# Test-time-training attention beside a gated feed-forward: the logit gradient as (p x a) - p x s on GpSimd in place of (a - s) x p on VectorE

## Chip, cores and metric

The kernel runs on the eight NeuronCores of one Trainium2 chip, one row of the batch on each core, with no exchange between them. The time is that of the slowest core, in microseconds of the device. Each core has five engines that run their own queues and meet through semaphores: PE (TensorE), VectorE (DVE), ScalarE (ACT), GpSimd (POOL) and SyncE (SP). Every queue runs in order: an instruction that waits holds all behind it.

## What is computed

For x of 1024 tokens by 128 on each core, the output is x plus an attention whose weights are updated chunk by chunk, plus a feed-forward of eight experts whose gates come from a top-p router. The attention has 16 heads of width 64 and 16 chunks of 64 tokens. Of its step over chunks this matters:

```
p_q = softmax(q_i W_in);   o = p_q W_out
p   = softmax(k_i W_in)
a   = einsum('bDhd,bnhd->bnhD', W_out, v_i)
s   = sum(p * a, over D)
g_z = -(p * a - p * s)
grad_in  = einsum('bnhd,bnhD->bDhd', k_i, g_z)
grad_out = einsum('bnhD,bnhd->bDhd', -p, v_i)
W_in  = w_i * W_in  - l_i * grad_in
W_out = w_o * W_out - l_o * grad_out
```

## The kernel before

The attention is cut into 64 units, one for each chunk and quad of heads (four heads, as two pairs). The kernel walks over 66 slots, and each engine has its own program with the same loop over slots. In slot r stand the softmax of unit r, the products a, kv and p_tok of unit r - 1, and the gradient and state update of unit r - 2. The order within a slot is written out by hand. The last chunk's four units do not learn, so the learning part runs for 60 units.

The names: z_ps holds the logits of q and k, nmax their negated maxima (L1036), ez the exponentials (L531), esum and erec their sums and reciprocals (L1080, L1084), pz the normalised probabilities, made on GpSimd (L439). TensorE transposes the k part of pz (pT, L827), ScalarE copies it to SBUF as p_tok (L560). a_ps is the product a in PSUM. tensor_tensor_reduce on VectorE (L1058) multiplies a by p_tok into pa_tok and sums it into s_tok, two instructions for the two heads and two reads of the accumulator. g_tok, the gradient of the logits, is made by two scalar_tensor_tensor (L1075) from a, s and p. kv (L1051) holds k and v in token order, scaled by the learning rates. TensorE forms the gradients grad from kv with p_tok and g_tok, VectorE adds them to states (L1070) after GpSimd has decayed states (L430). Attend (twice in eight slots) multiplies pz by out_map into b_y and waits for p_ready of the unit before it.

The rest of TensorE's slot is filler: projections of q, k and v for the next 256 tokens (slots 3 to 50), one `up` and one `down` product of an expert per slot, more at the end. The weights are split into a high and a low part; the low parts w_lo of the experts are made on GpSimd in slots 1 to 8 (L402). GpSimd also does three links of the router's chain of gates in slots 4 and 29 (L410, L413, L415). VectorE's small work of layernorm and gates (prob at L962, xn at L906) is set into slots by tables. qkT (L988) is the silu of q and k on VectorE.

VectorE's queue in a slot is: nmax, add of an expert's product (L1003), kv, pa_tok and s_tok, states, g_tok, esum, small work, erec, and then qkT where there is one. GpSimd's is: decay, pz, then w_lo or gates. The semaphores that the change touches: s_ready (s_tok and pa_tok done), g_ready (g_tok done), grad_mm (gradient products done).

Of the kernel before, what the change touches and what calls it, by code (L numbers as in the profile page):

```python
# [11 lines left out]
P = 128  # L12
CHUNK = 64
# [6 lines left out]
def build(nc, x, wqT, wkT, wvT, w1, w2, b2, front_pack, row_pack, state_pack, woT, out):  # L20
# [24 lines left out]
    with ctx:  # L45
        def sb(name, shape, dt=F32):
            return ctx.enter_context(nc.sbuf_tensor(name, shape, dt))
# [4 lines left out]
        def sem(name):  # L52
            return ctx.enter_context(nc.semaphore(name))
# [68 lines left out]
        erec = sb("erec", [P, 2, 4])  # L122
        pz = sb("pz", [P, 2, QUADS, 4, CHUNK])
        p_tok = sb("p_tok", [P, 2, 2, CHUNK])
        pa_tok = sb("pa_tok", [P, 2, CHUNK])
        g_tok = sb("g_tok", [P, 2, 2, CHUNK])
        s_tok = sb("s_tok", [P, 2, 2])
        kv = sb("kv", [P, 2, 2, 2, CHUNK])
# [14 lines left out]
        a_ps = b_ag[:, :, 0:CHUNK]  # L143
# [58 lines left out]
        a_mm = sem("a_mm")  # L202
        pT_mm = sem("pT_mm")
        p_tok_ready = sem("p_tok_ready")
        kv_mm = sem("kv_mm")
        kv_ready = sem("kv_ready")
        s_ready = sem("s_ready")
        g_ready = sem("g_ready")
        decayed = sem("decayed")
        grad_mm = sem("grad_mm")  # L210
# [97 lines left out]
        def live(r):  # L308
            return 0 <= r < UNITS
# [13 lines left out]
        def learns(r):  # L323
            return 0 <= r < LEARNERS
# [8 lines left out]
        def halves():  # L333
            return [(h, half_of(h)) for h in range(2)]
# [51 lines left out]
        @block.gpsimd  # L386
        def _(eng):
            eng.memset(minus_half[:], -0.5).then_inc(consts_set, 1)
            eng.memset(b2_s[:], 0.0).then_inc(zeros_set, 1)
            eng.memset(gateT[:], 0.0).then_inc(zeros_set, 1)  # L390
            eng.wait_ge(consts_set, 1)

            def guess_rstd(g):

                eng.wait_ge(ln_chain, g * LN_LINKS + 4)
                eng.tensor_tensor(rstd[:], var_eps[:], minus_half[:], ALU.pow).then_inc(rstd_guess, 1)

            def split_lo(n):

                _, parts = SPLIT[n]  # L400
                eng.wait_ge(hi_ready, n + 1)
                eng.tensor_tensor(parts[1], raw(n), parts[0].bitcast(F32), ALU.subtract)\  # L402
                    .then_inc(lo_rest_ready, 1)

            def gates(g, n):

                eng.wait_ge(gate_chain, g * GATE_LINKS + n)
                if n == 6:

                    op = eng.tensor_tensor(eq[:].rearrange("p t i j -> p t (i j)"), eq[:].rearrange("p t i j -> p t (i j)"),  # L410
                                           tri_s.unsqueeze(1).broadcast_to([P, GT, E * E]), ALU.mult)
                if n == 7:
                    op = eng.tensor_tensor(gt[:], gt[:], eq[:], ALU.add)  # L413
                if n == 8:
                    op = eng.tensor_tensor(eq[:], gt[:], prob[:].unsqueeze(2).broadcast_to([P, GT, E, E]), ALU.mult)  # L415
                op.then_inc(gate_chain, 1)

            guess_rstd(0)
            for n in range(VECTOR_SPLITS, QKV_SPLITS - 1):
                split_lo(n)  # L420

            for slot in range(SLOTS):
                if learns(r := slot - 1):

                    step, c, k, _, _ = unit_of(r)
                    bs = slice(2 * k, 2 * k + 2)
                    if c == 0 and k == 0 and step % 2 == 0:
                        eng.wait_ge(rates_ready, step // 2 + 1)
                    eng.wait_ge(a_mm, r + 1)
                    eng.tensor_tensor(states[:, 0:2, bs], states[:, 0:2, bs],  # L430
                                      wd_s[:, :, bs, step * SC + c].unsqueeze(3).broadcast_to([P, 2, 2, CHUNK]),
                                      ALU.mult).then_inc(decayed, 1)
                if live(r := slot):

                    eng.wait_ge(erec_ready, r + 1)

                    if r >= 2 * QUADS:
                        eng.wait_ge(attn_mm, attended(r))
                    eng.tensor_tensor(pz[:, r // QUADS % 2, r % QUADS], ez[:, r % 2], erec[:, r % 2].unsqueeze(2).broadcast_to([P, 4, CHUNK]),  # L439
                                      ALU.mult).then_inc(p_ready, 1)  # L440
                if slot in POOL_GATES_SLOT:
                    for n in POOL_GATE_LINKS:
                        gates(POOL_GATES_SLOT.index(slot), n)
                if slot == 0:
                    split_lo(QKV_SPLITS - 1)
                if 1 <= slot <= E:
                    split_lo(QKV_SPLITS + slot - 1)
                if slot == GUESS_SLOT:
                    guess_rstd(1)
# [155 lines left out]
        def _(eng):  # L605
# [158 lines left out]
            for slot in range(SLOTS):  # L764
# [20 lines left out]
                if learns(r := slot - 1):  # L785

                    step, c, k, _, _ = unit_of(r)
                    if step:
                        eng.wait_ge(vT_ready, (step - 1) * PAIRS + 2 * k + 2)
                    else:  # L790
                        eng.wait_ge(first_vT_ready, k + 1)
                    if r >= 1:
                        eng.wait_ge(g_ready, r)
                        eng.wait_ge(kv_ready, r)
                        eng.wait_ge(p_tok_ready, r)
                    else:
                        eng.wait_ge(xnT_copied, 2)
                    if r >= 2:
                        eng.wait_ge(state_ready, r - 1)
                    for b in range(2):  # L800
                        for s, rows in halves():
                            op = mm(a_ps[half_of(b), s ^ b], vT[rows, step % 2, k, c, b], w_outT[rows, 2 * k + (s ^ b)])
                    op.then_inc(a_mm, 1)
                if learns(r := slot - 2):

                    eng.wait_ge(p_tok_ready, r + 1)
                    eng.wait_ge(kv_ready, r + 1)
                    if not learns(r + 1):
                        eng.wait_ge(state_ready, r)
                        eng.wait_ge(g_ready, r + 1)  # L810
                    for which, rhs in ((1, p_tok), (0, g_tok)):
                        if which == 0:
                            eng.wait_ge(g_ready, r + 1)
                        for b, rows in halves():
                            for s in range(2):
                                op = mm(grad_ps[half_of(s), s ^ b, which], kv[rows, r % 2, which, s], rhs[rows, r % 2, s ^ b])
                    op.then_inc(grad_mm, 1)
# [52 lines left out]
        def _(eng):  # L870
# [161 lines left out]
            for slot in range(SLOTS):  # L1032
# [10 lines left out]
                if learns(r := slot - 1):  # L1043

                    step, c, k, _, _ = unit_of(r)
                    eng.wait_ge(kv_mm, r + 1)
                    if c == 0 and k == 0 and step % 2 == 0:
                        eng.wait_ge(rates_ready, step // 2 + 1)
                    if r >= 2:
                        eng.wait_ge(grad_mm, r - 1)  # L1050
                    eng.tensor_tensor(kv[:, r % 2].rearrange("p a s d -> p (a s) d"),  # L1051
                                      kv_ps.rearrange("p (a d) -> p a d", d=CHUNK),
                                      lr_s[:, k, :, step * SC + c].unsqueeze(2).broadcast_to([P, 4, CHUNK]),
                                      ALU.mult).then_inc(kv_ready, 1)

                    eng.wait_ge(p_tok_ready, r + 1)
                    for h in range(2):
                        op = eng.tensor_tensor_reduce(out=pa_tok[:, h], in0=a_ps[:, h], in1=p_tok[:, r % 2, h], scale=1.0,  # L1058
                                                      scalar=0.0, op0=ALU.mult, op1=ALU.add,
                                                      accum_out=s_tok[:, r % 2, h:h + 1])  # L1060
                    op.then_inc(s_ready, 1)
                if learns(r := slot - 2):
# [5 lines left out]
                        eng.wait_ge(p_tok_ready, r + 2)  # L1068
                    blocks = states[:, :, 2 * k:2 * k + 2]
                    eng.tensor_tensor(blocks, blocks, grad_ps.rearrange("p h i d -> p i h d"), ALU.add).then_inc(state_ready, 1)  # L1070
                if learns(r := slot - 1):

                    eng.wait_ge(s_ready, r + 1)
                    for h in range(2):
                        op = eng.scalar_tensor_tensor(g_tok[:, r % 2, h], a_ps[:, h], s_tok[:, r % 2, h:h + 1],  # L1075
                                                      p_tok[:, r % 2, h], ALU.subtract, ALU.mult)
                    op.then_inc(g_ready, 1)
                if live(r := slot):
                    eng.wait_ge(exp_ready, r + 1)
                    eng.tensor_reduce(esum[:, r % 2], ez[:, r % 2], AX.X, ALU.add).then_inc(esum_ready, 1)  # L1080
# [74 lines left out]
```

## Time and profile before

| | |
|---|---|
| median of 3 runs | 281.0 us (280.98 to 281.87) |
| the profiled execution | 281.75 us |
| its slowest core's span (core 5) | 279.7 us |
| spans of the eight cores | 276.3 to 279.7 us |
| TensorE busy | 263.2 us, 94% |
| VectorE busy | 206.0 us, 74% |
| ScalarE busy | 177.6 us, 63% |
| GpSimd busy | 100.0 us, 36% |

The span is from the first to the last instruction of core 5; 2.05 us of the profiled execution lie around it. Starts are counted from the start of the span. A row of the timeline gives start, duration, engine, line, operation, tile written and tiles read, and in brackets the idle time of the engine before it with what ended it. The granted clock of TensorE was 1.00 on this core over nearly the whole span. Matmuls overlap each other, so an end of a matmul row can lie after the start of the next.

### The profile page before, as it was taken

The page shows a single profiled execution, that of the slowest core. Times are in us where ns is not written, and L with a number is a line of the kernel's source. Part 1 is how long each engine was busy: PE and PEld are TensorE (multiplying, and loading weights), DVE is VectorE, ACT ScalarE, POOL GpSimd, SP SyncE. Part 2 cuts the span into 40 slices and gives each one's busy share as a digit, 9 for nine tenths or more (in the row PEclk, how much of TensorE's full clock was granted, in tenths as well). Part 3 has the DMA queues.
Part 4 walks back from the last instruction along what each step waited for, and adds up shares of the span by engine and source line. Part 5 has one row for each costly group of instructions (what it writes and reads, how often), then busy time and mean ns, then how long its engine had stood idle before and what let it go on. Part 6 is the DMA issues. An engine that isn't in the chain of part 4 may idle for free.

```text
span 279.7 us, 10916 instructions; the slowest of 8 cores (276.3 to 279.7 us)
## 1 busy us (share of the span) xinstructions
PE 263.2 (94%) x4168; PEld 239.1 (85%) x4168; DVE 206.0 (74%) x850; ACT 177.6 (63%) x606; POOL 100.0 (36%) x152
## 2 busy tenths in 40 slices
PE   3789587999999999999999999999999999999996
PEld 2558576899999889999989989999999998989995
DVE  2644788869877988768789778778878788778642
ACT  2465767766775686556766666566656666566661
POOL 2432458555333232322344233223333234224200
PEclk9999999999999999999999999999999999999999
DMA  6998001300000000000000000000000000000000
GB/s 175 216 299 246 2 2 43 81 33 1 7 2 2 4 2 19 4 2 4 2 2 2 5 2 12 12 4 4 2 2 2 4 2 22 4 4 2 2 2 19
DMA packets 7874, 8.80 MB, mean 31 GB/s; under 512 B 2632, under 2 KB 4880, under 8 KB 7824
## 3 DMA queue, kind: packets, MB, share of 16 engines
q1 hardware_dynamic: 7600, 7.87, 10.6%
q8 instruction: 34, 0.56, 0.8%
q10 hardware_dynamic: 224, 0.24, 0.3%
q14 instruction: 16, 0.13, 0.2%
HBM read 7.59 MB, written 0.52 MB: 29 GB/s over the span
## 4 chain that ended last, share of the span: by engine, by line
PE 81%; DVE 6%; issue 4%; SPq 3%; DMA 3%; POOL 1%; ACT 1%; POOLq 0%; DVEq 0%
PE b_exp L607 20%; PE b_up L607 14%; PE b_zm L607 12%; PE b_proj L607 11%; PE b_y L607 8%; PE b_ag L607 6%; PE b_ag L823 5%; DMA wo_s<-in_woT 3%; PE b_ag L827 2%; PE b_ag L824 2%; SPq L361 2%; POOL pz L439 1%; SPq L351 1%; DVE g_tok L1075 1%; DVE nmax L1036 1%
## 5 line engine op out<-in xcount | busy, mean ns | idle before, releaser
L531 ACT ACTIVATE ez<-b_zm,nmax 128x64 f32<-128x64 f32 x256 | 66.8, 320 | 64.8 <-DVE nmax L1036 64.8
L439 POOL TENSOR_TENSOR pz<-ez,erec 128x256 f32<-128x256 f32 x64 | 39.5, 617 | 140.9 <-DVE erec L1084 140.9
L607 PE MATMUL b_exp<-w_s,hbuf 128*128 128x128 f32 x504 | 66.8, 275 | 0.0
L607 PEld LDWEIGHTS b_exp<-w_s,hbuf 128*128 128x128 f32 x504 | 61.6, 191 | 0.3 <-issue 0.2
L525 ACT ACTIVATE hbuf<-b_up,front_s 128x256 f32<-128x256 f32 x112 | 48.5, 501 | 1.4 <-PE b_up L607 1.3
L1036 DVE TENSOR_REDUCE nmax<-b_zm 128x4 f32<-128x256 f32 x64 | 27.1, 423 | 29.2 <-PE b_zm L607 29.0
L430 POOL TENSOR_TENSOR states<-states,rates 128x256 f32<-128x256 f32 x60 | 37.4, 624 | 14.5 <-PE b_ag L607 11.5
L1051 DVE TENSOR_TENSOR kv<-b_ag,rates 128x256 f32<-128x256 f32 x60 | 25.4, 424 | 18.2 <-PE b_ag L824 16.2
L607 PE MATMUL b_zm<-wo_s,states 64*64 64x128 f32 x512 | 29.0, 297 | 4.8 <-DVE qkT L988 3.4
L607 PE MATMUL b_up<-xnT_hi,w_hi 128*128 128x256 f32 x112 | 32.4, 290 | 0.0
L607 PE MATMUL b_up<-xnT_hi,w_lo 128*128 128x256 f32 x112 | 31.5, 281 | 0.0
L607 PE MATMUL b_up<-xnT_lo,w_hi 128*128 128x256 f32 x112 | 31.3, 279 | 0.0
L1075 DVE SCALAR_TENSOR_TENSOR g_tok<-b_ag,s_tok,p_tok 128x64 f32<-128x64 f32 x120 | 28.2, 276 | 0.0
L1080 DVE TENSOR_REDUCE esum<-ez 128x4 f32<-128x256 f32 x64 | 26.2, 409 | 2.3 <-ACT ez L531 2.3
L568 ACT ACTIVATE out_map<-b_zm 128x256 f32<-128x256 f32 x64 | 26.0, 406 | 0.0
L560 ACT ACTIVATE p_tok<-b_ag 128x128 f32<-128x128 f32 x60 | 16.7, 279 | 14.4 <-PE b_ag L827 14.4
L607 PE MATMUL b_zm<-qkT,states 64*64 64x128 f32 x512 | 25.8, 271 | 0.0
L1058 DVE CUSTOM_DVE_ANT_0 pa_tok<-b_ag,p_tok 128x64 f32<-128x64 f32 x120 | 22.2, 222 | 4.8 <-ACT p_tok L560 2.1
L1070 DVE TENSOR_TENSOR states<-states,b_ag 128x256 f32<-128x256 f32 x60 | 25.0, 416 | 0.1
L607 PEld LDWEIGHTS b_zm<-wo_s,states 64*64 64x64 f32 x512 | 13.5, 132 | 12.7 <-DVE qkT L988 3.8
L1003 DVE SCALAR_TENSOR_TENSOR res<-b_exp,gate,res 128x128 f32<-128x128 f32 x63 | 21.6, 343 | 2.9 <-PE b_exp L607 2.8
L607 PEld LDWEIGHTS b_up<-xnT_hi,w_hi 128*128 128x128 f32 x112 | 21.2, 189 | 1.3 <-issue 1.2
(152 smaller groups left out, 615.9 us busy)
## 6 DMA issues: line engine op xcount, KB each, us to landing
raw_ring<-in_w SPq DMA_DIRECT2D x6, 256.0 KB, 2.8
res<-in_x SPq DMA_DIRECT2D x2, 256.0 KB, 4.0
qkT<-in_wqT SPq DMA_DIRECT2D x2, 256.0 KB, 5.5
qkT<-in_wkT SPq DMA_DIRECT2D x2, 256.0 KB, 5.4
qkT<-in_wvT SPq DMA_DIRECT2D x2, 256.0 KB, 6.7
states<-in_state_pack SPq DMA_DIRECT2D x8, 64.0 KB, 5.4
wo_s<-in_woT SPq DMA_DIRECT2D x1, 512.0 KB, 7.4
qkT<-in_w SPq DMA_DIRECT2D x2, 256.0 KB, 8.0
```

Source lines behind the costliest of these rows:

```text
L430: eng.tensor_tensor(states[:, 0:2, bs], states[:, 0:2, bs], wd_s[:, :, bs, step * SC + c].unsqueeze(3).broadcast_to([P, 2, 2, CHUNK]), ALU ...
L439: eng.tensor_tensor(pz[:, r // QUADS % 2, r % QUADS], ez[:, r % 2], erec[:, r % 2].unsqueeze(2).broadcast_to([P, 4, CHUNK]), ALU.mult).the ...
L525: op = eng.activation(hbuf[:, e % 2, ft], up_bank(i)[:, n * TOK:(n + 1) * TOK], ACT.Relu, bias=b1_s[:, e * FT + ft:e * FT + ft + 1])
L531: return eng.activation(ez[:, r % 2, n], z_ps[:, n % 2, n // 2], ACT.Exp, bias=nmax[:, r % 2, n:n + 1])
L568: eng.activation(out_map[:, odd, 2 * k:2 * k + 2], map_ps, ACT.Copy).then_inc(map_ready, 1)
L607: return eng.matmul(o, a, b, start=start, stop=stop, **kw)
L1036: eng.tensor_reduce(nmax[:, r % 2].rearrange("p (a b) -> p b a", b=2), z_ps, AX.X, ALU.max, negate=True)\
L1051: eng.tensor_tensor(kv[:, r % 2].rearrange("p a s d -> p (a s) d"), kv_ps.rearrange("p (a d) -> p a d", d=CHUNK), lr_s[:, k, :, step * SC ...
L1058: op = eng.tensor_tensor_reduce(out=pa_tok[:, h], in0=a_ps[:, h], in1=p_tok[:, r % 2, h], scale=1.0, scalar=0.0, op0=ALU.mult, op1=ALU.add ...
L1070: eng.tensor_tensor(blocks, blocks, grad_ps.rearrange("p h i d -> p i h d"), ALU.add).then_inc(state_ready, 1)
L1075: op = eng.scalar_tensor_tensor(g_tok[:, r % 2, h], a_ps[:, h], s_tok[:, r % 2, h:h + 1], p_tok[:, r % 2, h], ALU.subtract, ALU.mult)
L1080: eng.tensor_reduce(esum[:, r % 2], ez[:, r % 2], AX.X, ALU.add).then_inc(esum_ready, 1)
```

## The change

GpSimd gets two operations per learning unit between the decay of states and pz. The first multiplies p_tok by s_tok, broadcast over 64 columns, into a new tile ps_tok. The second subtracts ps_tok from pa_tok into g_tok. VectorE's two instructions that made g_tok from a_ps are gone. pa_tok, until now a result that nobody read, gets two buffers, and VectorE waits for g_ready of the unit before last ahead of writing it. TensorE's wait ahead of the a products, which protects a_ps, is for s_ready in place of g_ready.

```diff
-        pa_tok = sb("pa_tok", [P, 2, CHUNK])
+        pa_tok = sb("pa_tok", [P, 2, 2, CHUNK])
+        ps_tok = sb("ps_tok", [P, 2, CHUNK])
...
@@ gpsimd, after the decay @@
+                    if r >= 2:
+                        eng.wait_ge(grad_mm, r - 1)
+                    eng.wait_ge(s_ready, r + 1)
+                    eng.tensor_tensor(ps_tok[:], p_tok[:, r % 2], s_tok[:, r % 2].unsqueeze(2).broadcast_to([P, 2, CHUNK]),
+                                      ALU.mult).then_inc(ps_ready, 1)
+                    eng.wait_ge(ps_ready, r + 1)
+                    eng.tensor_tensor(g_tok[:, r % 2], pa_tok[:, r % 2], ps_tok[:], ALU.subtract).then_inc(g_ready, 1)
@@ tensor, ahead of the a products @@
-                        eng.wait_ge(g_ready, r)
+                        eng.wait_ge(s_ready, r)
@@ tensor, ahead of the gradient products @@
                     if not learns(r + 1):
                         eng.wait_ge(state_ready, r)
-                        eng.wait_ge(g_ready, r + 1)
@@ vector @@
                     eng.wait_ge(p_tok_ready, r + 1)
+                    if r >= 2:
+                        eng.wait_ge(g_ready, r - 1)
                     for h in range(2):
-                        op = eng.tensor_tensor_reduce(out=pa_tok[:, h], in0=a_ps[:, h], in1=p_tok[:, r % 2, h], scale=1.0,
+                        op = eng.tensor_tensor_reduce(out=pa_tok[:, r % 2, h], in0=a_ps[:, h], in1=p_tok[:, r % 2, h], scale=1.0,
...
-                if learns(r := slot - 1):
-
-                    eng.wait_ge(s_ready, r + 1)
-                    for h in range(2):
-                        op = eng.scalar_tensor_tensor(g_tok[:, r % 2, h], a_ps[:, h], s_tok[:, r % 2, h:h + 1],
-                                                      p_tok[:, r % 2, h], ALU.subtract, ALU.mult)
-                    op.then_inc(g_ready, 1)
```

On GpSimd, from the pz of slot 3 to the pz of slot 5 (w_lo is the low part of an expert's weights, the three rows of eq and gt are the gate links, states is the decay), the order before is:

```order
L439 TENSOR_TENSOR pz<-ez,erec 128x256
L402 TENSOR_TENSOR w_lo<-raw_ring,w_hi 128x512
L430 TENSOR_TENSOR states<-states,rates 128x2x128
L439 TENSOR_TENSOR pz<-ez,erec 128x256
L410 TENSOR_TENSOR eq<-eq,front_s 128x256
L413 TENSOR_TENSOR gt<-gt,eq 128x256
L415 TENSOR_TENSOR eq<-gt,prob 128x256
L402 TENSOR_TENSOR w_lo<-raw_ring,w_hi 128x512
L430 TENSOR_TENSOR states<-states,rates 128x2x128
L439 TENSOR_TENSOR pz<-ez,erec 128x256
```

and the same stretch of the changed kernel, from the w_lo on:

```order
L404 TENSOR_TENSOR w_lo<-raw_ring,w_hi 128x512
L432 TENSOR_TENSOR states<-states,rates 128x2x128
L439 TENSOR_TENSOR ps_tok<-p_tok,s_tok 128x128
L442 TENSOR_TENSOR g_tok<-pa_tok,ps_tok 128x128
L449 TENSOR_TENSOR pz<-ez,erec 128x256
L412 TENSOR_TENSOR eq<-eq,front_s 128x256
L415 TENSOR_TENSOR gt<-gt,eq 128x256
L417 TENSOR_TENSOR eq<-gt,prob 128x256
L404 TENSOR_TENSOR w_lo<-raw_ring,w_hi 128x512
L432 TENSOR_TENSOR states<-states,rates 128x2x128
L439 TENSOR_TENSOR ps_tok<-p_tok,s_tok 128x128
L442 TENSOR_TENSOR g_tok<-pa_tok,ps_tok 128x128
```

The two new operations stand between the decay and pz, in every slot that learns.

On VectorE, in a late slot, from nmax on (ISA is the multiply with sum and the read of its accumulator), before:

```order
L1036 TENSOR_REDUCE nmax<-b_zm 128x2x2
L1003 SCALAR_TENSOR_TENSOR res<-b_exp,gate,res 128x128
L1051 TENSOR_TENSOR kv<-b_ag,rates 128x256
L1058 ISA pa_tok,s_tok<-b_ag,p_tok 128x64
L1058 ISA s_tok 128x1
L1058 ISA pa_tok,s_tok<-b_ag,p_tok 128x64
L1058 ISA s_tok 128x1
L1070 TENSOR_TENSOR states<-states,b_ag 128x2x128
L1075 SCALAR_TENSOR_TENSOR g_tok<-b_ag,s_tok,p_tok 128x64 x2
L1080 TENSOR_REDUCE esum<-ez 128x4
L1084 RECIPROCAL erec<-esum 128x4
```

and now:

```order
L1045 TENSOR_REDUCE nmax<-b_zm 128x2x2
L1012 SCALAR_TENSOR_TENSOR res<-b_exp,gate,res 128x128
L1060 TENSOR_TENSOR kv<-b_ag,rates 128x256
L1069 ISA pa_tok,s_tok<-b_ag,p_tok 128x64
L1069 ISA s_tok 128x1
L1069 ISA pa_tok,s_tok<-b_ag,p_tok 128x64
L1069 ISA s_tok 128x1
L1081 TENSOR_TENSOR states<-states,b_ag 128x2x128
L1084 TENSOR_REDUCE esum<-ez 128x4
L1088 RECIPROCAL erec<-esum 128x4
```

The pair of g_tok is gone from between states and esum; the rest keeps its order.

## Rows read from the trace of the kernel before

**Rows 1.** Page, part 1: busy us, share of the span, instructions

```profile
PE 263.2 (94%) x4168; PEld 239.1 (85%) x4168; DVE 206.0 (74%) x850; ACT 177.6 (63%) x606; POOL 100.0 (36%) x152
```

**Rows 2.** Waits by pair: us in total, times, longest us

```profile
PE b_zm L607 <- DVE qkT L988: 3.4, 2, 1.9
...
PE b_ag L827 <- POOL pz L439: 1.0, 3, 0.4
...
PE b_y L607 <- POOL pz L439: 0.9, 3, 0.4
```

**Rows 3.** GpSimd's groups by form: busy us, mean ns; idle before

```profile
L439 POOL TENSOR_TENSOR pz<-ez,erec 128x256 f32<-128x256 f32 x64 | 39.5, 617 | 140.9 <-DVE erec L1084 140.9
...
L402 POOL TENSOR_TENSOR w_lo<-raw_ring,w_hi 128x512 fp32r<-128x512 f32 x6 | 7.7, 1276 | 0.9 <-ACT w_hi L459 0.8
...
L413 POOL TENSOR_TENSOR gt<-gt,eq 128x256 f32<-128x256 f32 x2 | 1.5, 732 | 0.2
```

**Rows 4.** Timeline from 234 us, slot 53 (start us, duration us)

```profile
233.57 0.61 POOL L439 TENSOR_TENSOR pz<-ez,erec 128x256 f32<-128x256 f32 x1 [1.86 <-DVE erec L1084]
...
234.26 0.30 PE L827 MATMUL b_ag<-front_s,pz 128*128 128x128 f32 x1
...
235.26 0.08 DVE L1058 DVE_READ_ACCUMULATOR2_ANT s_tok<- 128x1 f32 x1
235.26 0.42 DVE L1070 TENSOR_TENSOR states<-states,b_ag 128x256 f32<-128x256 f32 x1
...
235.59 0.47 DVE L1075 SCALAR_TENSOR_TENSOR g_tok<-b_ag,s_tok,p_tok 128x64 f32<-128x64 f32 x2
235.97 0.41 DVE L1080 TENSOR_REDUCE esum<-ez 128x4 f32<-128x256 f32 x1
...
236.42 0.18 DVE L1084 RECIPROCAL erec<-esum 128x4 f32<-128x4 f32 x1
...
236.68 0.61 POOL L439 TENSOR_TENSOR pz<-ez,erec 128x256 f32<-128x256 f32 x1 [1.92 <-DVE erec L1084]
...
237.54 0.33 PE L607 MATMUL b_y<-out_map,pz 128*64 128x128 f32 x2 [0.44 <-POOL pz L439]
```

**Rows 5.** Timeline of PE: first matmuls of slots 51, 52 and 61

```profile
226.88 0.45 PE L607 MATMUL b_zm<-wo_s,states 64*64 64x128 f32 x8
229.90 0.45 PE L607 MATMUL b_zm<-wo_s,states 64*64 64x128 f32 x8
...
260.58 0.45 PE L607 MATMUL b_zm<-wo_s,states 64*64 64x128 f32 x8
```

**Rows 6.** Chain that ended last, 207 to 218 us: the two attends

```profile
208.03 1.02 PE b_y L607 x16
...
216.16 1.24 PE b_y L607 x20
```

**Rows 7.** Timeline, 40 to 50 us: slots 3 to 6

```profile
40.98 1.29 POOL L402 TENSOR_TENSOR w_lo<-raw_ring,w_hi 128x512 fp32r<-128x512 f32 x1
...
42.16 0.41 DVE L1070 TENSOR_TENSOR states<-states,b_ag 128x256 f32<-128x256 f32 x1
...
43.58 0.61 POOL L439 TENSOR_TENSOR pz<-ez,erec 128x256 f32<-128x256 f32 x1 [0.73 <-DVE erec L1084]
...
47.69 0.62 POOL L430 TENSOR_TENSOR states<-states,rates 128x256 f32<-128x256 f32 x1
...
48.27 0.62 POOL L439 TENSOR_TENSOR pz<-ez,erec 128x256 f32<-128x256 f32 x1
...
48.99 1.09 PE L607 MATMUL b_y<-out_map,pz 128*64 128x128 f32 x16 [1.18 <-issue]
```

**Rows 8.** Timeline of VectorE and GpSimd: prob (gates) in slots 2 and 28

```profile
35.61 1.27 POOL L402 TENSOR_TENSOR w_lo<-qkT,w_hi 128x512 fp32r<-128x512 f32 x1
35.66 1.27 DVE L962 TENSOR_TENSOR prob<-gexp,grec 128x32 f32<-128x32 f32 x1
...
140.73 0.18 DVE L962 TENSOR_TENSOR prob<-gexp,grec 128x32 f32<-128x32 f32 x1
```

More of the change, by code:

```diff
@@ L204, in build @@
         p_tok_ready = sem("p_tok_ready")
+        ps_ready = sem("ps_ready")
         kv_mm = sem("kv_mm")
```

## The prediction

> **What bounds the kernel now.** I read the page first. TensorE is busy 94% of the span, VectorE 74%, GpSimd 36% [rows 1]. A per-slot saving on VectorE therefore buys nothing by itself; it is worth something only where TensorE waits. The waits grouped by pair come next: after the loads have landed, TensorE's waits are few: 3.4 us for qkT (two waits, slots 2 and 3), 1.0 us in three waits of the pT transpose for pz, 0.9 us in three waits of attend for pz [rows 2]. The reader is to see that pz, made on GpSimd, is the one product of the softmax loop that TensorE waits for.
>
> Then the timeline of one slot with little filler, slot 53 [rows 4]. There is a loop through the engines: pT on PE (234.26), p_tok on ScalarE, pa_tok and s_tok on VectorE (the last read of s_tok ends at 235.34), states (235.26), g_tok (235.59), esum (235.97), erec (ends 236.60), pz on POOL (236.68 to 237.29), and the next pT or attend. From the end of s_tok to the start of pz it takes 236.68 - 235.34 = 1.34 us, and It is the same 1.34 in nearly every slot of the recurrence, early, middle or late. One turn, from the pz of slot 52 at 233.57 to that of slot 53, is 236.68 - 233.57 = 3.11 us [rows 4]. TensorE's own work in such a slot is 3.02 us, the distance of the first two z rows [rows 5]. So in slots 52 to 60, which have neither a projection nor a second `up`, the loop and TensorE nearly tie and the loop is the longer. In the slots before, TensorE has 0.35 us or 0.7 us of projection more, and pz is there in time.
>
> How much of that stage is waiting: z of slot 52 starts at 229.90 and z of slot 61 at 260.58 [rows 5]. Nine slots take 30.68 us. Their own work is 9 x 3.02 = 27.18, and two attends of 1.02 and 1.24 [rows 6], together 29.44. The rest, 1.24 us, is the price of the loop.
>
> **What the change removes.** 120 scalar_tensor_tensor on VectorE, two per slot. They stand between states and esum and take 235.97 - 235.59 = 0.38 us of its queue each slot [rows 4]. esum reads ez, which ScalarE has finished by then. So erec comes 0.38 us earlier and pz could start 1.34 - 0.38 = 0.96 us after s_tok.
>
> **What it adds.** Two operations of 128 elements on GpSimd, ps_tok and g_tok, between the decay and pz. No row has this size. GpSimd takes 732 ns for 256 elements of two full inputs and 1276 ns for 512 [rows 3]: 544 ns per 256 elements, so a fixed part of 188 ns. By that line g_tok (two full inputs) costs 0.19 + 0.27 = 0.46 us. ps_tok reads s_tok as one broadcast value per head; the nearest row is pz, which also has a broadcast input, 617 ns for 256 [rows 3]. With the same fixed part: 0.19 + 0.43/2 = 0.40 us. The bounds: half the price of the 256-element rows (0.31 and 0.37 us) and the whole price (0.62 and 0.73). I take 0.40 and 0.46, since the two full-input rows give the slope. Each has a wait on a fresh semaphore, 0.08 us as from erec to pz (236.60 to 236.68) [rows 4]; from one ready GpSimd operation to the next there is no gap, rather 0.04 us of overlap (47.69 + 0.62 against 48.27) [rows 7]. So g_tok ends, and pz may start, at s_tok + 0.08 + 0.40 + 0.08 + 0.46 - 0.04 = 0.98 us. That is a tie with VectorE's 0.96. Behind ps_tok's wait for s_ready only pz is queued in a steady slot, and pz would wait for erec as long anyway.
>
> **g_tok's reader.** PE's grad for this g_tok stands in the next slot, after z and a. Before, g_tok ends 235.59 + 0.47 = 236.06; now it would end at 235.34 + 1.02 = 236.36, and its matmuls come behind the 16 of z and map and the 8 of a in the slot whose predecessor's z began 3 us earlier. I book nothing at these prices; at the upper bounds (0.49 us more) it is about a tie. The a matmuls now wait for s_ready, which is long there, and the one dropped wait of the last slot is repeated by the loop below it: nothing.
>
> **Late slots (52 to 60).** The turn falls from 3.11 to 2.75 us, under TensorE's 3.02. TensorE becomes the bound. Of the 1.24 us I keep 0.1 for the attend whose wait is 0.44, 0.36 of which goes [rows 4]: gain 1.1 us.
>
> **Middle.** Of the three attend waits [rows 2] two belong to the late slots; the third, 0.24 us in slot 30, goes: gain 0.24 us. The other slots have pz early already.
>
> **Early slots.** Two things happen. First, z of slots 2 and 3 waits for qkT at the end of VectorE's queue, in which g_tok stands: 2 x 0.38 = 0.8 us earlier. Second, in slots 3 to 5 GpSimd is full: w_lo (1.29), decay (0.62), pz, three gate links, w_lo, decay, pz [rows 7]. Attend of slot 6 waits 1.18 us for that last pz, at 48.99. Follow it: w_lo of 40.98 starts 0.8 earlier, 40.2; decay 1.25 later (its 1.29 less the overlap), 41.45; ps_tok 0.58 later, 42.03; g_tok 0.48 later; pz 0.42 later, 42.93, where it was 43.58 with 0.73 of idle before it. From there the old distance 48.27 - 43.58 = 4.69 plus 0.90 for the second pair gives pz at 48.52 against 48.27. The 0.8 us are spent, and attend is later by about 0.2 us: loss 0.2.
>
> A VectorE operation can stand still beside GpSimd. prob takes 0.18 us at 140.73 and 1.27 us at 35.66, where it ends 0.05 us after GpSimd's w_lo (35.61 to 36.88) [rows 8]. The per-slot operations of VectorE show no such stretch: states at 42.16 beside w_lo takes its usual 0.41 us [rows 7]. So I book the stall only where small gate and layernorm operations meet ps_tok or g_tok: about slot 16, where xn stands before erec, gets nothing (pz there stays late and the wait of pT stays). The Trainium skill, GPSIMD Engine Reference, section 1 (Specifications), names this: the two engines share SBUF interfaces, and contention comes from VectorE instructions in a 2-port mode or with two SBUF inputs. The trace agrees by prob, whose inputs are both in SBUF; without that rule the sum would be up to 0.4 us better, the longest of the three waits of pT [rows 2].
>
> **Sum.** -1.1 - 0.24 + 0.2 = -1.1 us. The profiled execution took 281.75 us (span 279.7 and 2.05 around it): it would be 280.6. On the median, 281.0, that gives **279.9 us**.
>
> **Rivals.**
> (A) The GpSimd operations cost near the whole price of 256 elements: pz at s_tok + 0.08 + 0.62 + 0.08 + 0.73 - 0.04 = 1.47, 0.13 later than before. The late loop grows by 9 x 0.13 = 1.2 us, the early chain by 2 x 0.49 on top of 0.2 = 1.2, slot 30 by 0.1: 281.0 + 2.5 = 283.5. It decides from a pair of about 1.2 us on. For it: no row of this size. Against: the line through two sizes.
> (B) The early GpSimd queue eats more: w_lo waits for something other than TensorE and does not start earlier. Then attend of slot 6 is 0.2 + 0.8 = 1.0 later: -1.1 - 0.24 + 1.0 = -0.3, 280.7.
> (C) The late slots' 3.06 us are TensorE's own and only attend's three waits come back, 0.9 us less the 0.08 that stays of the 0.44 [rows 2, 4]: -0.8 + 0.2 = -0.6, 280.4.
> (D) ps_tok and g_tok slow the esum and states beside them by the 0.38 us saved. Then pz gains nothing, 281.0 plus 0.8 + 0.2 early: 282.0. Against it: states beside w_lo was not stretched [rows 7].
> That the change does not do what it says is excluded: the g_tok rows are gone from VectorE's order and stand on GpSimd.
>
> **Chances.** Forecast 0.42, A 0.13, B 0.18, C 0.17, D 0.10. About 0.3%, 0.84 us, is what a measurement of this kernel can tell from no change. Forecast is mostly beyond it, B and C within it: faster 0.43, same 0.37, slower 0.20. The range runs from 279.0 (all 1.24 + 0.4 + 0.24 back and the early loss gone by the lower prices) to 282.2 (D, and half of A).
>
> **What would show it.** Right: the distance s_tok to pz near 1.0 us in slot 53, ps_tok plus g_tok near 0.86, z to z 3.02 in the late slots, attend of slot 30 without a wait, and attend of slot 6 waiting behind a longer GpSimd chain. Wrong: a pair of 1.2 us or more, esum or states longer than 0.42, or late slots still at 3.06.

## The result and the profile after

The changed kernel takes 280.9 us against 282.36 us before (medians of 22 runs each; the 281.0 at the head of this document was the median of the first three, so the forecast is compared by its difference and not by its 279.9). The ratio is 0.9947, with a 95% interval of 0.9928 to 0.9967: 1.5 us faster (0.0053 x 282.36), more than the 0.3% that a measurement can tell from no change. The forecast was 1.1 us. The profiled execution took 279.49 us (span 277.5 on core 7).

The page's first part, to be read against [rows 1]:

```profile
PE 260.5 (94%) x4168; PEld 237.1 (85%) x4168; DVE 182.6 (66%) x730; ACT 177.0 (64%) x606; POOL 149.3 (54%) x272
```

VectorE has lost 120 instructions and 23 us, GpSimd has gained 120 and 49 us. TensorE stays at 94%: what decides is again only where it waits. The groups of the page, with the prices of the two new operations and of the two VectorE operations beside them:

```profile
L439 POOL TENSOR_TENSOR ps_tok<-p_tok,s_tok 128x128 f32<-128x128 f32 x60 | 24.0, 400 | 59.3 <-DVE s_tok L1069 59.3
...
L442 POOL TENSOR_TENSOR g_tok<-pa_tok,ps_tok 128x128 f32<-128x128 f32 x60 | 27.5, 458 | 4.7
L1084 DVE TENSOR_REDUCE esum<-ez 128x4 f32<-128x256 f32 x64 | 26.5, 413 | 2.3 <-ACT ez L541 2.3
...
L1081 DVE TENSOR_TENSOR states<-states,b_ag 128x256 f32<-128x256 f32 x60 | 25.0, 417 | 0.0
```

400 and 458 ns: the line through two sizes gave 0.40 and 0.46 us. esum takes 413 ns (409 before) and states 417 (416 before), so nothing is slowed beside the pair. TensorE's waits by pair, against [rows 2]:

```profile
PE b_zm L617 <- DVE qkT L997: 2.3, 2, 1.4
PE b_ag L617 <- POOL g_tok L442: 2.1, 2, 1.6
...
PE b_ag L836 <- POOL pz L449: 0.2, 1, 0.2
```

The wait for qkT fell from 3.4 to 2.3 us, that of pT for pz from 1.0 to 0.2, that of attend for pz (0.9) is off the list. In their place stands a wait that was not there: 2.1 us for g_tok, in two slots.

The timeline of the late slots, to be read against [rows 4, 5] (first matmuls of z in slots 52, 53 and 61; between them the end of slot 53):

```profile
228.69 0.45 PE L617 MATMUL b_zm<-wo_s,states 64*64 64x128 f32 x8
...
231.71 0.45 PE L617 MATMUL b_zm<-wo_s,states 64*64 64x128 f32 x8
...
233.92 0.08 DVE L1069 DVE_READ_ACCUMULATOR2_ANT s_tok<- 128x1 f32 x1
...
234.15 0.40 POOL L439 TENSOR_TENSOR ps_tok<-p_tok,s_tok 128x128 f32<-128x128 f32 x1 [0.92 <-DVE s_tok L1069]
234.25 0.41 DVE L1084 TENSOR_REDUCE esum<-ez 128x4 f32<-128x256 f32 x1
234.63 0.46 POOL L442 TENSOR_TENSOR g_tok<-pa_tok,ps_tok 128x128 f32<-128x128 f32 x1
234.70 0.18 DVE L1088 RECIPROCAL erec<-esum 128x4 f32<-128x4 f32 x1
...
235.04 0.61 POOL L449 TENSOR_TENSOR pz<-ez,erec 128x256 f32<-128x256 f32 x1
...
235.91 1.09 PE L617 MATMUL b_y<-out_map,pz 128*64 128x128 f32 x16 [0.16 <-issue]
...
258.45 0.45 PE L617 MATMUL b_zm<-wo_s,states 64*64 64x128 f32 x8
```

The read of s_tok ends at 234.00, pz starts at 235.04: 1.04 us, where it was 1.34. erec is done at 234.88, so pz now waits for g_tok ahead of it in GpSimd's queue. Slot 52 takes 3.02 us, the nine slots 258.45 - 228.69 = 29.76, where they took 30.68 [rows 5].

The timeline of the early slots, against [rows 7] (z of slot 1, then slots 2, 3, 5 and 6, then z of slot 7):

```profile
24.63 0.45 PE L617 MATMUL b_zm<-wo_s,states 64*64 64x128 f32 x8
...
30.07 0.59 DVE L965 TENSOR_TENSOR gin<-router_logits,ngmax 128x32 f32<-128x32 f32 x1
...
34.15 0.19 DVE L971 TENSOR_TENSOR prob<-gexp,grec 128x32 f32<-128x32 f32 x1
...
39.17 1.29 POOL L404 TENSOR_TENSOR w_lo<-raw_ring,w_hi 128x512 fp32r<-128x512 f32 x1 [0.41 <-ACT w_hi L469]
...
41.98 0.34 PE L617 MATMUL b_ag<-g_tok,kv 64*64 64x64 f32 x8 [0.57 <-POOL g_tok L442]
...
44.77 1.28 POOL L404 TENSOR_TENSOR w_lo<-raw_ring,w_hi 128x512 fp32r<-128x512 f32 x1
...
46.00 0.62 POOL L432 TENSOR_TENSOR states<-states,rates 128x256 f32<-128x256 f32 x1
46.58 0.40 POOL L439 TENSOR_TENSOR ps_tok<-p_tok,s_tok 128x128 f32<-128x128 f32 x1
47.06 0.45 POOL L442 TENSOR_TENSOR g_tok<-pa_tok,ps_tok 128x128 f32<-128x128 f32 x1
...
47.47 0.61 POOL L449 TENSOR_TENSOR pz<-ez,erec 128x256 f32<-128x256 f32 x1
...
47.57 0.34 PE L617 MATMUL b_ag<-g_tok,kv 64*64 64x64 f32 x8 [1.57 <-POOL g_tok L442]
...
48.18 1.09 PE L617 MATMUL b_y<-out_map,pz 128*64 128x128 f32 x16 [0.27 <-issue]
...
51.64 0.45 PE L617 MATMUL b_zm<-wo_s,states 64*64 64x128 f32 x8
```

In TensorE's slot 6 (its z stands at 45.10) GpSimd works off w_lo, decay, ps_tok, g_tok and pz without a gap. TensorE stands still for 1.57 us ahead of the matmuls of grad, and attend, which waited 1.18 us for pz before, has 0.27 left.

Where a program of eight cores starts its recurrence differs by some us between cores and runs (z of slot 1 stood at 21.0 to 27.5 us). The distances between z rows do not, so the runs are compared by these. A column is the distance from the first z row of one slot to that of another. All are us, and the cores of a kernel agree within 0.2 unless two values stand (there they go with the granted clock of TensorE, see the end of the experiments; the names are those of the headings below):

| kernel | 1 to 7 | 16 to 18 | 30 to 31 | 52 to 61 |
|---|---|---|---|---|
| before | 27.0 or 27.35 | 9.37 | 4.69 | 30.65 |
| after | 27.0, one core 28.58 | 9.23 | 4.40 | 29.75 |
| removal alone | 25.25 | 8.99 | 4.40 | 29.65 |
| addition alone | 28.3 or 29.9 | 9.36 | 4.69 | 30.65 |
| VectorE in two slots | 25.65 | 9.23 | 4.40 | 29.74 |
| early half alone | 27.0 or 28.55 | 9.37 | 4.69 | 30.65 |
| dearer pair | 27.0 or 28.55 | 9.21 | 4.62 | 30.34 |
| late half alone | 27.0 or 27.35 | 9.36 | 4.70 | 29.75 |
| VectorE in two slots, xn moved | 25.67 | 8.79 | 4.40 | 29.75 |
| VectorE in two slots, xn and w_lo moved | 24.85 | 8.79 | 4.40 | 29.75 |

Slots 18 to 30 take 47.77 us in every kernel, slots 31 to 52 80.6 to 80.7, slots 7 to 16 34.95 to 35.12. The difference after less before is thus -0.90 (late), -0.29 (slot 30), -0.14 (slot 16) and 0 to -0.35 (early): -1.3 to -1.7 us, beside -1.5 measured. On the core that takes 28.58 in the early slots, its 1.57 us more take about all of it back.

### The profile page after: what moved, and what is told of

Its sections match the earlier page's. It is cut to its first block, busy times and chain, and to the rows that moved or that the text cites. A ratio compares the mean times of both kernels' runs of the same rounds, so it can differ in the third digit from the quotient of the medians.

```text
span 277.5 us, 11031 instructions; the slowest of 8 cores (273.9 to 277.5 us)
## 1 busy us (share of the span) xinstructions
PE 260.5 (94%) x4168; PEld 237.1 (85%) x4168; DVE 182.6 (66%) x730; ACT 177.0 (64%) x606; POOL 149.3 (54%) x272
## 4 chain that ended last, share of the span: by engine, by line
PE 86%; SPq 3%; POOL 3%; DVE 3%; DMA 2%; issue 1%; ACT 1%; DVEq 0%; POOLq 0%
PE b_exp L617 20%; PE b_up L617 15%; PE b_zm L617 13%; PE b_proj L617 11%; PE b_y L617 9%; PE b_ag L617 7%; PE b_ag L832 5%; DMA wo_s<-in_woT 2%; PE b_ag L836 2%; PE b_ag L833 2%; SPq L363 2%; SPq L353 1%; POOL w_lo L404 1%; DVE qkT L997 1%; POOL states L432 0%
## 5 line engine op out<-in xcount | busy, mean ns | idle before, releaser
L439 POOL TENSOR_TENSOR ps_tok<-p_tok,s_tok 128x128 f32<-128x128 f32 x60 | 24.0, 400 | 59.3 <-DVE s_tok L1069 59.3
L617 PE MATMUL b_up<-xnT_hi,w_lo 128*128 128x256 f32 x112 | 31.5, 281 | 0.0
L617 PE MATMUL b_up<-xnT_lo,w_hi 128*128 128x256 f32 x112 | 31.3, 280 | 0.0
L442 POOL TENSOR_TENSOR g_tok<-pa_tok,ps_tok 128x128 f32<-128x128 f32 x60 | 27.5, 458 | 4.7
```

What stands on the lines that cost most here:

```text
L439: eng.tensor_tensor(ps_tok[:], p_tok[:, r % 2], s_tok[:, r % 2].unsqueeze(2).broadcast_to([P, 2, CHUNK]), ALU.mult).then_inc(ps_ready, 1)
L442: eng.tensor_tensor(g_tok[:, r % 2], pa_tok[:, r % 2], ps_tok[:], ALU.subtract).then_inc(g_ready, 1)
L617: return eng.matmul(o, a, b, start=start, stop=stop, **kw)
```

## The experiments

**Removal alone.** GpSimd's pair is left out, and grad multiplies pa_tok in place of g_tok (the term p x s of the gradient is left out).

```diff
-                    eng.tensor_tensor(ps_tok[:], p_tok[:, r % 2], s_tok[:, r % 2].unsqueeze(2).broadcast_to([P, 2, CHUNK]),
-                                      ALU.mult).then_inc(ps_ready, 1)
-                    eng.tensor_tensor(g_tok[:, r % 2], pa_tok[:, r % 2], ps_tok[:], ALU.subtract).then_inc(g_ready, 1)
-                    for which, rhs in ((1, p_tok), (0, g_tok)):
+                    for which, rhs in ((1, p_tok), (0, pa_tok)):
```

> VectorE's two g_tok operations are gone and GpSimd gets nothing: the gradient product reads pa_tok in place of g_tok, so g_tok = pa - p*s is left out. This is the most that the removal can give. Theory M (the loop s_tok to pz falls by 0.38 us and TensorE gets it back only where it waited; GpSimd's pair is hidden except in the early chain): s_tok to pz 0.96, slots 52 to 61 take 29.7 us (30.65 before, 29.75 in the changed kernel), slot 30 takes 4.40, slots 16 to 18 take 9.0 (9.37 before, 9.23 changed, since xn no longer meets g_tok on GpSimd), slots 1 to 7 take about 25.6 (27.0 to 27.4 before, 27.0 changed). In all about 3 us under before. Rival L (the gain comes from less work on VectorE as such, wherever it is): the middle slots 18 to 30 and 31 to 52 get shorter too. Rival S (the early slots are held by the gate chain on VectorE, not by GpSimd's queue): slots 1 to 7 stay near 27.0 and the whole is about 1.7 us under before.

Measured: 278.6 us against 281.84, ratio 0.9874 [0.9823, 0.9926]. Its z rows, slots 52 and 61 in the timeline of TensorE:

```profile
227.79 0.45 PE L610 MATMUL b_zm<-wo_s,states 64*64 64x128 f32 x8
...
257.44 0.45 PE L610 MATMUL b_zm<-wo_s,states 64*64 64x128 f32 x8
```

257.44 - 227.79 = 29.65: in the late slots the changed kernel is within 0.1 us of the most that the removal gives. Early it is 27.0 against 25.25 (25.6 was expected), so there the added pair takes 1.75 us back. The middle slots are as long as in every kernel, so rival L falls; the early ones do not stay near 27.0, so rival S does too.

**Addition alone.** VectorE computes g_tok as before, and GpSimd computes it too, into a tile that no product reads (g2_tok).

```diff
+                        eng.tensor_tensor(g2_tok[:], pa_tok[:, r % 2], ps_tok[:], ALU.subtract).then_inc(ps_ready, 1)
...
+                    for h in range(2):
+                        op = eng.scalar_tensor_tensor(g_tok[:, r % 2, h], a_ps[:, h], s_tok[:, r % 2, h:h + 1],
+                                                      p_tok[:, r % 2, h], ALU.subtract, ALU.mult)
+                    op.then_inc(g_ready, 1)
```

> g_tok is still made on VectorE as before, and GpSimd makes the two new operations as well, into tiles that nobody reads. Theory M: GpSimd is free again 1.04 us after s_tok, before erec (1.34), so pz does not move: s_tok to pz 1.34, slots 52 to 61 take 30.65, slot 30 4.69, middle unchanged. Only slots 1 to 7 get longer, by about 1.0 us (two pairs of 0.9 in the chain w_lo, decay, pair, pz, gate links, w_lo, decay, pair, pz, less 0.73 that was idle). Whole: 1.0 us over before. Rival P (GpSimd's traffic slows VectorE's states and esum beside it): states or esum longer than 0.42, s_tok to pz over 1.4, slots 52 to 61 over 31.2, whole 2 us or more over before.

Measured: ratio 1.0101 [1.004, 1.0161], 2.8 us slower, where 1.0 was expected. Late slots, slot 30 and slots 16 to 18 are as before, against rival P; the pair costs something only in slots 2 to 6. Slot 6 in the timeline:

```profile
50.35 1.38 PE L622 MATMUL b_y<-out_map,pz 128*64 128x128 f32 x16 [2.04 <-issue]
```

Attend waits 2.04 us for the pz of 49.63, 0.86 more than before: the second pair. Three cores took 28.3, which is 1.0 to 1.3 us over before. Five took 29.9; their other 1.5 us have a cause of their own, the clock (below).

**VectorE in two slots.** GpSimd takes the pair except where its queue is full: with r 3 and 4 the two operations go back to VectorE.

```diff
+        def on_pool(r):
+            return r not in (3, 4)
...
+                    if on_pool(r):
...
-                        eng.wait_ge(s_ready, r)
+                        eng.wait_ge(s_ready if on_pool(r - 1) else g_ready, r)
...
+                if learns(r := slot - 1) and not on_pool(r):
```

> The changed kernel, but for units 3 and 4 (slots 4 and 5, where GpSimd also does the gate links) g_tok is made on VectorE as before. Theory M: the chain on GpSimd from w_lo in slot 3 to pz in slot 5 is shorter by the two pairs; attend of slot 6 starts about 1.4 us earlier; slots 1 to 7 take about 25.6 us against 27.0 in both kernels; all else as in the changed kernel. Whole: 1.4 us under the changed kernel, 2.9 under before. Rival S (the early slots are held by the gate chain on VectorE or by loads): slots 1 to 7 stay near 27.0, whole equal to the changed kernel.

Measured: 278.49 us, ratio 0.9888 [0.9824, 0.9951]. The early stretch is 25.65, with everything else as in the changed kernel: as expected, and against rival S. The wait for g_tok is gone and attend waits for pz as before:

```profile
48.61 0.60 POOL L455 TENSOR_TENSOR pz<-ez,erec 128x256 f32<-128x256 f32 x1
...
49.31 1.09 PE L623 MATMUL b_y<-out_map,pz 128*64 128x128 f32 x16 [1.15 <-issue]
```

**Early half and late half.** The same edit with `return r < 8`, and with `return r >= 50`.

> GpSimd makes g_tok for units 0 to 7 only; from unit 8 on VectorE does, as before. Theory M: slots 1 to 7 as in the changed kernel (27.0), everything later as before (slots 52 to 61 30.65, slot 30 4.69, slots 16 to 18 9.37): 0 to 0.3 us under before. Rival Q (the change in the early slots is what gives the measured 1.5 us, the late slots only follow): most of the 1.5 us is there already.

> GpSimd makes g_tok from unit 50 on only (slots 51 to 60). Theory M: slots 52 to 61 take 29.75 (30.65 before), slots 1 to 7 27.0 to 27.4 with qkT's waits of 1.9 and 1.5 as before, slot 30 4.69, slots 16 to 18 9.37: the late part is 0.9 us by itself and independent of the early slots. Rival Q (the gain needs the change in all slots): 30.3 or more.

Measured: the early half took 283.52 us against 281.84, ratio 1.0057 [1.0027, 1.0087]; the late half 281.75 in a single run, beside 282.8. The distances add up: the early half has the changed kernel's early stretch and the old late one, the late half the reverse. The 0.90 us of the late slots are thus a saving that nothing early gives or takes. That the early half is 1.6 us slower in the whole was not expected: by the distances it should have tied. Three of its cores took 28.55, but so do cores of the changed kernel, which is 1.5 us faster than before and by the distances only 1.33 us ahead of this one. The distances and the clock do not account for the whole time here; what does stays open.

**A dearer pair.** From slot 9 on (r of 8 and more) a third operation like ps_tok stands between the two, its result unused.

```diff
+                    if r >= 8:
+                        eng.tensor_tensor(g2_tok[:], p_tok[:, r % 2], s_tok[:, r % 2].unsqueeze(2).broadcast_to([P, 2, CHUNK]),
+                                          ALU.mult)
```

> The changed kernel with one more 128-element multiply on GpSimd between ps_tok and g_tok, from unit 8 on, into a tile that nobody reads: the pair costs 1.26 in place of 0.86 us. Theory M (the late slots are bound by the loop s_tok to pz until it falls under TensorE's own 3.02): s_tok to pz 1.42 (1.04 in the changed kernel, 1.34 before), slots 52 to 61 take 31.3 to 31.5 us (29.75 changed, 30.65 before), slot 30 4.77, slots 1 to 7 27.0 as in the changed kernel, middle slots unchanged. Whole about 2.0 us over the changed kernel. Rival C (the late slots are TensorE's own and only the waits that the trace shows count): slots 52 to 61 at 30.0 or less.

Measured: ratio 0.9982 [0.995, 1.0014], late slots 30.34. The expected 31.3 to 31.5 was wrong, and so was 2.0 us over the changed kernel: by the ratios it is about 1 us. One late slot of the timeline (the row of L443 is the third operation):

```profile
240.79 0.08 DVE L1073 DVE_READ_ACCUMULATOR2_ANT s_tok<- 128x1 f32 x1
241.02 0.40 POOL L440 TENSOR_TENSOR ps_tok<-p_tok,s_tok 128x128 f32<-128x128 f32 x1 [2.12 <-DVE s_tok L1073]
...
241.37 0.40 POOL L443 TENSOR_TENSOR g_tok<-p_tok,s_tok 128x128 f32<-128x128 f32 x1
...
241.73 0.46 POOL L446 TENSOR_TENSOR g_tok<-pa_tok,ps_tok 128x128 f32<-128x128 f32 x1
242.15 0.61 POOL L453 TENSOR_TENSOR pz<-ez,erec 128x256 f32<-128x256 f32 x1
```

The third operation starts 0.35 us after ps_tok, and g_tok 0.36 after it: two steps of 0.36 in place of one of 0.48. It partly fills the hand-over on the semaphore and costs 0.24 us, not the 0.40 that I had added. So pz starts 242.15 - 240.87 = 1.28 us after s_tok, still under the 1.34 of before. In order of that distance, the nine late slots take 29.65 (0.95 to 0.96 us, removal alone), 29.75 (1.04), 30.34 (1.28) and 30.65 (1.34). The last of these also holds for the addition alone, which has the pair and VectorE's g_tok (pz of 236.63 behind an s_tok read that ends at 235.29). The late time follows the start of pz, though not in proportion; what GpSimd carries ahead of it does not show as such. Rival C, for which the late slots were TensorE's own and at most 30.0 here, falls with this.

**xn moved.** VectorE in two slots again, and the last xn of the layernorm goes one place back, behind erec.

```diff
-        LN_AT = {... (16, 1): 8}
+        LN_AT = {... (16, 2): 8}
```

> As the run with units 3 and 4 on VectorE, and xn of slot 16 is put behind erec in place of ahead of it (one entry of the layernorm table). Theory M: slots 1 to 7 take 25.65, slots 16 to 18 take 9.0 in place of 9.23 since pz of slot 16 no longer waits for xn, slots 52 to 61 29.75. Whole 1.6 us under the changed kernel, 3.1 under before. Rival (xn is then late for the transposes of slot 17): slots 16 to 18 stay at 9.2 or get longer.

Measured: 279.83 us against 282.8, ratio 0.9887 [0.9839, 0.9935]. Slots 16 to 18 fall from 9.23 to 8.79, more than the 9.0 expected, and not as by the rival. The timeline of the changed kernel there:

```profile
90.31 0.41 DVE L1084 TENSOR_REDUCE esum<-ez 128x4 f32<-128x256 f32 x1
90.64 1.35 DVE L915 TENSOR_SCALAR xn<-res,mean,rstd 128x128 f32<-128x128 f32 x4
...
92.16 0.61 POOL L449 TENSOR_TENSOR pz<-ez,erec 128x256 f32<-128x256 f32 x1 [1.02 <-DVE erec L1088]
```

and of this one:

```profile
89.90 0.41 DVE L1101 TENSOR_REDUCE esum<-ez 128x4 f32<-128x256 f32 x1
90.35 0.18 DVE L1105 RECIPROCAL erec<-esum 128x4 f32<-128x4 f32 x1
90.44 1.46 DVE L923 TENSOR_SCALAR xn<-res,mean,rstd 128x128 f32<-128x128 f32 x4
90.69 0.61 POOL L455 TENSOR_TENSOR pz<-ez,erec 128x256 f32<-128x256 f32 x1
```

erec no longer stands behind xn. From the start of esum to that of pz it takes 0.79 us (89.90 to 90.69) in place of 1.85 (90.31 to 92.16), and pT has no wait left there.

**w_lo behind pz.** The same with one more edit: the w_lo that GpSimd makes at the end of slot 4, ahead of decay and pz of slot 5, goes behind that pz. It is this pz that attend of slot 6 waits for.

```diff
+                if slot == 5:
+                    split_lo(QKV_SPLITS + slot - 2)
-                if 1 <= slot <= E:
+                if 1 <= slot <= E and slot != 4:
```

> As the run before it in this list, and GpSimd makes the w_lo of slot 4 only in slot 5, behind pz. Theory M (attend of slot 6 waits for the serial GpSimd queue gate links, w_lo, decay, pz): the wait of 1.15 us of attend in slot 6 goes, slots 1 to 7 take about 24.6 in place of 25.65. Whole 2.6 us under the changed kernel. Rival G (VectorE's gate chain or the next decay takes the place of that wait): slots 1 to 7 at 25.3 or more.

Measured: 278.43 us against 282.8, ratio 0.9832 [0.9779, 0.9885], the lowest ratio of all. It was not measured beside the changed kernel; by the distances it is 27.0 - 24.85 + 0.44 = 2.6 us faster than that one. Its timeline:

```profile
46.14 0.61 POOL L455 TENSOR_TENSOR pz<-ez,erec 128x256 f32<-128x256 f32 x1 [0.36 <-DVE erec L1107]
...
46.71 2.55 POOL L407 TENSOR_TENSOR w_lo<-raw_ring,w_hi 128x512 fp32r<-128x512 f32 x2
...
46.85 1.09 PE L625 MATMUL b_y<-out_map,pz 128*64 128x128 f32 x16 [0.34 <-issue]
```

Attend's wait falls from 1.15 to 0.34 us, and the early slots from 25.67 to 24.85 (24.6 was expected); GpSimd's work is the same. So 0.8 of the 1.2 us that attend waited in the kernel before came from the order of GpSimd's work.

**The changed kernel again.** On one core of the profile after, slot 6 takes 8.11 us, on the seven others 6.54. Two more runs, on another chip than the experiments above, were to show whether that is one core's mishap.

> The changed kernel as it is, another look at the granted clock of TensorE behind its wait of slot 6 (1.57 us for g_tok and 0.27 for pz). Theory H (a wait of this length lets the clock fall to half on some cores, by chance, and costs 1.55 us there): on 0 to 4 of 8 cores slots 1 to 7 take 28.5 us at a clock of 0.50 in slot 6, on the others 27.0. Rival (the one core at 28.6 in the first look was a single disturbance): 27.0 on all eight.

> The same kernel a further time, for the count of cores. Theory H: 0 to 4 of 8 cores at 28.5 us with a clock of 0.50 in slot 6. Rival: 27.0 on all eight.

Measured: 2 of 8 cores, and 5 of 8, one more than expected (282.29 and 282.74 us, beside 283.01 before). With the profile after that makes 8 of 24 cores, so it was no single disturbance. The table of windows, core 6 of the profile after (columns: stretch, its length, busy us of each engine with instructions, granted TensorE clock as a share of full speed, DMA share, GB/s; the idle of slot 6 ends at 45.65 on this core):

```profile
43.00:45.00 2.00, 1.07 (x35) 0.81 (x33) 2.00 (x6) 0.75 (x2) 2.00 (x3) 1.00 0.00 0
45.00:47.00 2.00, 1.08 (x22) 0.97 (x24) 0.99 (x4) 0.52 (x2) 1.92 (x4) 1.00 0.50 131
47.00:48.00 1.00, 1.00 (x12) 0.83 (x9) 0.23 (x1) 0.07 (x1) 0.97 (x2) 0.82 0.00 0
48.00:49.00 1.00, 1.00 (x7) 1.00 (x7) 0.95 (x7) 1.00 (x5) 0.24 (x1) 0.50 0.57 125
...
50.00:51.00 1.00, 1.00 (x7) 1.00 (x6) 0.00 (x0) 1.00 (x3) 0.27 (x1) 0.50 0.00 0
```

and core 7 behind the same idle, which ends at 47.57 there, 1.92 us later, so that its 50 to 51 us are core 6's 48 to 49:

```profile
50.00:51.00 1.00, 1.00 (x11) 1.00 (x11) 1.00 (x7) 1.00 (x6) 0.38 (x1) 1.00 0.67 152
```

On core 6 the granted clock is 0.50, that is 1.2 GHz, from about 47.6 to 51 us, and TensorE works on 7 matmuls in a microsecond where core 7 at 2.4 GHz works on 11. That is the 1.57 us by which its slot 6 is longer. Counted over all kernels: 8 of 24 cores of the changed kernel, 3 of 8 with the early half, 2 of 8 with the dearer pair, 5 of 8 with the addition alone. These are the four kernels in which TensorE stands still for about 1.57 us or more in one piece in slot 6 (2.04 with the addition alone). In the other six, whose longest wait there is 1.2 us, it is none of 48 cores.

The kernel before has such drops too, in slot 2, where TensorE waits 1.91 us for qkT. Core 6 of the profile before:

```profile
28.27 0.45 PE L607 MATMUL b_zm<-wo_s,states 64*64 64x128 f32 x8 [1.91 <-DVE qkT L988]
...
32.92 0.19 DVE L962 TENSOR_TENSOR prob<-gexp,grec 128x32 f32<-128x32 f32 x1
```

and its window behind that wait:

```profile
30.00:31.00 1.00, 1.00 (x7) 1.00 (x6) 0.84 (x7) 0.96 (x4) 1.00 (x2) 0.50 0.00 0
```

It is so on 4 of 8 cores before, 4 of 8 with the addition alone and 1 of 8 with the late half. In the other kernels, where the change or the experiment has cut this wait to 1.4 us, it is none of 72 cores. In the kernel before these drops cost nothing in the sum: TensorE would wait 1.51 us for the next qkT anyway (0.29 are left on core 6), so slot 2 is only 0.05 to 0.16 us longer, and slot 4 is 0.5 shorter (next section). The cores with the drop are those at 27.0 before, the others those at 27.35. Length alone does not say when the clock falls: behind the 1.5 us wait of slot 3, on the 15 cores that have it, no drop followed.

## Why the prediction was right, and where it was not

The direction, the place and most of the size were right: 0.90 of the 1.5 us come from slots 52 to 60 and 0.29 from slot 30. That the sum came so near is in part luck: the late term was 0.2 us too large, and slots 30, 16 and the early ones were together 0.4 to 0.7 us too small.

- **Prices of the pair.** 0.40 and 0.458 us against 0.40 and 0.46. Rival A, the whole price of 256 elements, falls by the groups. The dearer pair goes part of the way to it, with pz at 1.28 us where A had 1.47: there the late slots are still shorter than before. A's own 1.47 was not tried.
- **s_tok to pz.** 1.04 us against 0.98. The step at fault is the first hand-over: I took 0.08 us, as from erec to pz, and from the end of s_tok (234.00) to ps_tok (234.15) it is 0.15. The other is 0.08 (234.55 to 234.63).
- **Late slots.** Gain 0.90 against 1.1. The turn did fall under TensorE's 3.02. The step at fault is the rest that was kept: 29.75 - 29.44 leaves 0.31 us, and I kept 0.1. The attend at 235.91 still waits 0.16, and by the chain the two attends take 1.09 and 1.27 us, 0.10 more than the 1.02 and 1.24 of the middle slots [rows 6].
- **Slot 30.** 0.29 against 0.24.
- **Slot 16.** 0.14 against nothing. xn was stretched beside ps_tok and g_tok, as feared: 1.35 us in place of 1.11 before. But only by 0.24, less than the 0.38 that g_tok left, and the wait of pT fell from 0.36 to 0.22. Without the stretch it would be 0.38 (removal alone).
- **Early slots, first term.** I booked z of slots 2 and 3 at 2 x 0.38 us earlier. Measured are 0.51 and 0.55 (5.58 and 3.87 us against 6.09 and 4.42). 0.38 was g_tok's step where it follows states; in slot 2 it follows s_tok, and from the last s_tok read to esum it is 0.51 (29.41 to 29.92), now 0. w_lo of 40.98 stood 15.90 us behind z of slot 1 and now stands 14.54 behind: 1.36 us earlier, not 0.8. What is left over the 1.06 goes with prob, which no longer stands beside w_lo: 0.19 us in place of 1.27 [rows 8]. The profile before shows this link by itself: on the cores with the drop in slot 2 prob starts ahead of w_lo and takes 0.19 us there too (32.92 above), and from z of slot 4 to z of slot 5 it is 3.0 us in place of 3.53 (2.9 in the changed kernel).
- **Early slots, second term.** Each pair lengthens GpSimd's queue by 0.90 us, as worked out; in the z rows it is 0.45 in slot 5 and 0.90 in slot 6 (4.58 and 6.54 against 4.13 and 5.64). With the larger head start the sum is -0.35 where I had +0.2: the wrong sign, from the mis-sized first term. Against cores of before that have the drop in slot 2 it is 0. The experiments show what this small sum hides: the stretch is 1.75 us shorter with no pair on GpSimd at all, and 1.35 without those of units 3 and 4.
- **g_tok's reader.** This step failed. I let it cost nothing, by the distances of a steady slot. In slots 5 and 6 GpSimd is late, and grad stands ahead of attend in TensorE's queue: it waits 0.57 and 1.57 us. Most of the second wait is attend's old one, moved forward. By itself it costs little: with the addition alone, where the pair has no reader, slot 6 takes the same 6.54 us on the cores without a drop, and slot 5 takes 4.2 to 4.4 against 4.58. But the idle is longer in one piece than the 1.18 us that it replaces, and the 1.57 us are followed by the drop.
- **The clock.** Nothing in the prediction spoke of it. One core in three loses 1.55 us behind that idle, while the drops of slot 2, which cost nothing, are gone. The slowest core sets the time, so the kernel pays when such a core is among the latest; how often that is the case, and so how much of it is in the measured 1.5 us, stays open.

Rival B (1.0 us later) and rival D (282.0) fall by w_lo at 39.17 and by esum and states at 413 and 417 ns. Rival C said that the late slots are TensorE's own at 3.06: they run at 3.02 to 3.03 now, and 0.90 us came back there, where C allowed 0.8 with slot 30's 0.24 in it.

The rule cited from the Trainium skill, GPSIMD Engine Reference, section 1, on SBUF interfaces shared with VectorE, bears up by the rows after. gin, with two inputs in SBUF, took 0.25 us in slot 2 before, where it began late in pz, and takes 0.59 now beside pz of 30.00, ending at 30.66, 0.05 after it; states with one input in PSUM and esum with one input are as long as before. In slot 16 xn was longer by 0.24 us, where up to 0.4 was booked; xn has one tensor input and two of one column, and no row here tells whether it ran in a 2-port mode, so that its stretch goes by this rule is not shown.

## What to carry to other kernels

Moving an operation off a busy engine pays by the start of the product that the bounding engine waits for, and the same operations on the other engine can cost as much elsewhere: look for the slots in which the receiving queue is already full, and leave them out (two slots here were worth 1.35 us). Where a full queue cannot be emptied, its order may be changed: one w_lo behind pz gave 0.8 us. Before a wait is called harmless because it only replaces another, see how long the bounding engine stands still in one piece, and read its granted clock behind it on every core.

## What the runs showed of the hardware

- A pause of 1.57 us in TensorE's work, in a stretch in which it was busy 1.07 and 1.08 of 2.00 us each (the pause included), was followed by a granted clock of 0.50 (1.2 GHz) until about 51 us on one core and by 1.00 on core 7 of the same execution; the other six took their usual 6.5 us for the slot, too. Each time it cost some 1.55 us. Behind pauses of 1.2 us and less at the same place it was seen on none of 48 cores. In slot 2 a pause of 1.91 us was followed by 0.50 on 9 of 24 cores, one of 1.4 us on none of 72, and there it cost nothing.
- GpSimd's price for 128 elements a partition: 400 ns with a broadcast input, 458 ns with two full inputs. In these rows an operation that waits for its predecessor's semaphore starts 0.08 us after its end; one that needs no wait starts 0.04 to 0.05 us before it. So the independent operation between two dependent ones cost 0.24 us of its 0.40 in the dearer pair.
- VectorE's prob, with two inputs in SBUF, took 0.19 us by itself and 1.27 us beside GpSimd's w_lo, on different cores of one execution.
